# Cross-attention of a small decoder in pairs of chunks, and a norm of batch 1 among the experts of batch 0 in two parts

## The diff under test

The items of cross-attention are taken in pairs of chunks, the two chunks in turn for each tile of tokens. The turned rest keys of the four heads of a pair lie in one tile of 128 rows, two heads in each half, so one turn (with 32 of the 128 columns for each head) serves two items, and the rest product of each chunk reads its own row half. The value products of a pair go to two banks. Turns of the 128 keys are made for two items at once. The rest values are laid out to match, by four products of 256 columns and four copies in place of two of 512. In the first mixture the norm of batch 1 is begun behind expert 0 and ended behind expert 1, the residual of batch 1 is added after it, and PE takes the turn and the logits of batch 1 one expert later. In the causal attentions one output copy and the addition of the projection of batch 0 stand somewhat earlier.

```diff
@@ -109,7 +109,7 @@
 
         vx = values_x[:, 0:NB * H * XD].rearrange("p (b n d) -> p b n d", b=NB, n=H)
 
-        vr = values_x[0:2 * RP, NB * H * XD:].rearrange("p (b c n) -> p b c n", b=NB, c=XC)
+        vr = values_x[:, NB * H * XD:NB * H * XD + NB * XC // 2 * P].rearrange("p (b c n) -> p b c n", b=NB, c=XC // 2)
         w1 = [sb("w1_l0", [P, E * F0 * P]), early[:].rearrange("p a n -> p (a n)")]
...
@@ -163,13 +163,13 @@
         xrs = sb("xrs", [P, 4, 2])
         flat = pT[:].rearrange("p a h n -> p (a h n)")
 
-        xpT = flat[:, 0:4 * TOK].rearrange("p (a h q) -> p a h q", a=2, h=2)
-        xrT = flat[0:2 * RP, 4 * TOK:6 * TOK].rearrange("p (a q) -> p a q", a=2)
-
-
-        xp = flat[:, 6 * TOK:6 * TOK + 8 * CTX].rearrange("p (a h k) -> p a h k", a=4, h=2)
-        xq = o_quad[:, 0:8 * RP].rearrange("p (a h k) -> p a h k", a=4, h=2)
-        xs = flat[:, 6 * TOK + 8 * CTX:6 * TOK + 12 * CTX].rearrange("p (a h k) -> p a h k", a=2, h=2)
+        xpT = flat[:, 0:8 * TOK].rearrange("p (a e h q) -> p a e h q", a=2, e=2, h=2)
+        xrT = flat[:, 8 * TOK:10 * TOK].rearrange("p (a q) -> p a q", a=2)
+        xp = flat[:, 10 * TOK:10 * TOK + 8 * CTX].rearrange("p (a h k) -> p a h k", a=4, h=2)
+        xs = flat[:, 10 * TOK + 8 * CTX:10 * TOK + 12 * CTX].rearrange("p (a h k) -> p a h k", a=2, h=2)
+        xq = [part.rearrange("p (t e h k) -> p t e h k", t=NT, e=2, h=2)
+              for part in (o_quad[:, 0:TOK], flat[:, 10 * TOK + 12 * CTX:11 * TOK + 12 * CTX])]
+        xo_bank = (bank[7], bank[6])
 
 
...
@@ -313,9 +313,11 @@
                         last = mm(o[:], ctxT[:, at:at + P], wv_x[:, 512 * c:512 * c + 512],
                                   start=True, stop=True)
                     elif kind == "rest":
-                        for h in range(2):
-                            last = mm(o[RP * h:RP * h + REM, :], ctxT[:, at + P:at + CTX], by_head[:, :, h, :],
-                                      start=True, stop=True)
+                        for e in range(2):
+                            for h in range(2):
+                                row = 2 * RP * e + RP * h
+                                last = mm(o[row:row + REM, 0:TOK // 2], ctxT[:, at + P:at + CTX], by_head[:, e::2, h, :],
+                                          start=True, stop=True)
                     elif kind == "keys1":
                         loaded(pe, "l1kv")
...
@@ -590,41 +592,50 @@
                                   kTx[r, b, c, :], start=True, stop=True)
                     last.then_inc(S("s_full"), 1)
 
-                def transposes(i):
-
-                    g = XC * NT * b + i
-                    t = i % NT
-                    if b and i == 0:
+                def transposes(k):
+
+                    g = XC * NT // 2 * b + k
+                    if b and k == 0:
                         pe.wait_ge(sem("a2_v_ready"), 1)
                         pe.wait_ge(sem("a2_v_copied"), 1)
-                    pe.wait_ge(S("p_normed"), g + 1)
-                    if g % 2 == 0 and g >= 4:
-                        pe.wait_ge(S("pT_ready"), g // 2 - 1)
-                    if t == 0 and g >= 4:
-                        pe.wait_ge(S("rT_ready"), g // NT)
-                    o = bank[4 + g // 2 % 2]
-                    for hh in range(2):
-                        at = (2 * (g % 2) + hh) * P
-                        last = tr(o[:, at:at + P], xp[:, g % 4, hh, 0:P], ident)
-                    if g % 2:
-                        last.then_inc(S("pT_full"), 1)
-                    last = tr(bank[6][0:2 * RP, t * P:t * P + P], xq[:, g % 4].rearrange("p h k -> p (h k)"), ident)
+                    if g >= 2:
+                        pe.wait_ge(S("pT_ready"), g - 1)
+                    for e in range(2):
+                        pe.wait_ge(S("p_normed"), 2 * g + e + 1)
+                        for hh in range(2):
+                            at = (2 * e + hh) * P
+                            last = tr(bank[4 + g % 2][:, at:at + P], xp[:, (2 * g + e) % 4, hh, 0:P], ident)
+                    last.then_inc(S("pT_full"), 1)
+
+                def turn_rest(pair):
+
+                    g = XC // 2 * b + pair
+                    if g:
+                        pe.wait_ge(S("oT_ready"), 2 * g)
+                    for t in range(NT):
+                        last = tr(bank[6][:, t * P:t * P + P], xq[g % 2][:, t].rearrange("p e h k -> p (e h k)"), ident)
                     last.then_inc(S("rT_full"), 1)
 
-                def values(c, part):
-
-
-                    g = XC * b + c
-                    if part == 0:
-                        pe.wait_ge(S("pT_ready"), 2 * g + 2)
+                def values(pair, e):
+
+                    g = XC // 2 * b + pair
+                    if e == 0:
+                        pe.wait_ge(S("pT_ready"), NT * (g + 1))
                         if g:
-                            pe.wait_ge(S("oT_ready"), g)
-                    if part < 2:
-                        mm(bank[7][XD * part:XD * part + XD, :], vx[:, b, 2 * c + part, :],
-                           xpT[:, g % 2, part, :], start=True, stop=True)
+                            pe.wait_ge(S("oT_ready"), 2 * g - 1)
                     else:
                         pe.wait_ge(S("rT_ready"), g + 1)
-                        mm(bank[7][:], vr[:, b, c, :], xrT[:, g % 2, :], start=False, stop=True,
+                    for hh in range(2):
+                        mm(xo_bank[e][XD * hh:XD * hh + XD, :], vx[:, b, 2 * (2 * pair + e) + hh, :],
+                           xpT[:, g % 2, e, hh, :], start=True, stop=True)
+
+                def rest_values(pair):
+
+                    g = XC // 2 * b + pair
+                    pe.wait_ge(S("rT_ready"), g + 1)
+                    for e in range(2):
+                        r = slice(2 * RP * e, 2 * RP * e + 2 * RP)
+                        mm(xo_bank[e][:], vr[r, b, pair, :], xrT[r, g % 2, :], start=False, stop=True,
                            skip_group_check=True).then_inc(S("o_full"), 1)
 
                 n = XC * NT
...
@@ -639,12 +650,16 @@
                         keep_busy(4 if i == 8 else 2, bank[7])
                     if i == n + 5:
                         keep_busy(4, bank[0])
-                    if 4 <= i < n + 4:
-                        transposes(i - 4)
-                    for part, delay in enumerate((9, 9, 10)):
-                        c, r = divmod(i - delay, NT)
-                        if r == 0 and 0 <= c < XC:
-                            values(c, part)
+                    if i >= 5 and i % 2 and i < n + 5:
+                        transposes((i - 5) // 2)
+                    pair, r = divmod(i - 12, 8)
+                    if 0 <= pair < XC // 2:
+                        if r == 0:
+                            turn_rest(pair)
+                        if r in (1, 2):
+                            values(pair, r - 1)
+                        if r == 3:
+                            rest_values(pair)
                 loaded(pe, "wo_x")
                 keep_busy(3, bank[0])
                 pe.wait_ge(S("oT_ready"), XC * (b + 1))
...
@@ -821,9 +836,9 @@
                         hidden(3, g)
                     if 1 <= g <= E:
                         down(3, g - 1)
-                    if g == 3:
+                    if g == 4:
                         turn_z(3, 1)
-                    if g == 4:
+                    if g == 5:
                         pe.wait_ge(zT_ready, zt_index(3, 1) + 1)
                         logits(3, 1)
                     if g == E + 5:
...
@@ -1118,7 +1134,7 @@
                     g = n * b + i
                     act.wait_ge(S("max_done"), g + 1)
                     if g >= 4:
-                        act.wait_ge(S("rT_full"), g - 3)
+                        act.wait_ge(S("pT_full"), g // 2 - 1)
                     for hh in range(2):
                         last = af(xp[:, g % 4, hh, 0:CTX], xs[:, g % 2, hh, :], ACT.Exp,
                                   bias=xneg[:, g % 2, hh:hh + 1], scale=-1.0,
@@ -1128,13 +1144,12 @@
                 def copy_pT(k):
 
                     g = n // 2 * b + k
+                    pair, t = divmod(g, NT)
                     act.wait_ge(S("pT_full"), g + 1)
-                    if g >= 4:
-                        act.wait_ge(S("o_full"), g // 2 - 1)
-                    at = g % 2 * 2 * P
-                    nc.scalar.copy(xpT[:, g // 2 % 2, :, at:at + 2 * P].rearrange("p h (t q) -> p t h q", t=2),
-                                   bank[4 + g % 2][:].rearrange("p (t h q) -> p t h q", t=2, h=2))\
-                        .then_inc(S("pT_ready"), 1)
+                    if t == 0 and pair >= 2:
+                        act.wait_ge(S("o_full"), 2 * (pair - 1))
+                    nc.scalar.copy(xpT[:, pair % 2].rearrange("p e h q -> p (e h) q")[:, :, t * P:t * P + P],
+                                   bank[4 + g % 2][:].rearrange("p (e q) -> p e q", q=P)).then_inc(S("pT_ready"), 1)
 
```

(77 more changed lines are left out.)

## The computation

```python
def cross_attention(q, k, v, mask, Wq, Wk, Wv, Wo, bo):   # 16 heads of 64, 154 keys
    qh, kh, vh = heads_split(q @ Wq), heads_split(k @ Wk), heads_split(v @ Wv)
    dots = einsum('bhid,bhjd->bhij', qh, kh) * 64 ** -0.5
    dots = where(mask[:, None], -finfo.max, dots)
    out = einsum('bhij,bhjd->bhid', softmax(dots, -1), vh)
    return merge_heads(out) @ Wo + bo

x = x + cross_attention(layernorm(x), ctx, ctx, mask, ...)
y = layernorm(x)                                          # then y = y + attention(layernorm(y))
z = layernorm(y) * ln2_w
x = x + y + sum over the best 2 of 8 experts of gate_e * (gelu(z @ w1_e) @ w2_e)
```

## The kernel as it stood

| | before |
|---|---|
| median of 3 executions | 627.96 us |
| lowest, highest | 627.88, 633.66 us |
| the profiled execution's own time | 633.63 us |
| its span in the profile | 631.8 us |
| mean granted clock of PE | 0.976 |
| PE busy | 568.0 us (90%) |
| DVE busy | 345.0 us (55%) |
| ACT busy | 369.0 us (58%) |
| GpSimd busy | 113.8 us (18%) |

### Its profile

One profiled execution on the slowest core, in us unless ns is written; L12 is line 12 of the kernel. 1 busy time (PEld: TensorE's weight loads), 2 busy tenths in 40 slices (PEclk: granted clock), 3 DMA queues, 4 the chain that ended last, 5 costly groups with the idle time before them and its releaser, 6 DMA issues. The chain is left out here.

```text
span 631.8 us, 12118 instructions
## 1 busy us (share of the span) xinstructions
PE 568.0 (90%) x4222; PEld 339.3 (54%) x4235; DVE 345.0 (55%) x1573; ACT 369.0 (58%) x875; POOL 113.8 (18%) x208
## 2 busy tenths in 40 slices
PE   8897988989998978988898888979997999999998
PEld 4534343444443644445544443656683577777777
DVE  6777774846563366735677766556526362414112
ACT  3767785747773267733788777425663756335431
POOL 4277000003552145621340000000001000000000
PEclk9998897999998999999799999889999999999999
DMA  6700000000000000005300000000000000000000
GB/s 211 221 1 2 1 3 1 2 1 2 2 1 1 0 2 1 2 1 185 84 2 3 2 2 2 0 2 2 1 0 2 0 1 2 1 0 18 1 0 18
DMA packets 9596, 12.27 MB, mean 19 GB/s; under 512 B 2360, under 2 KB 7104, under 8 KB 9280
## 3 DMA queue, kind: packets, MB, share of 16 engines
q1 hardware_dynamic: 9536, 11.50, 5.9%
HBM read 10.97 MB, written 0.52 MB: 18 GB/s over the span
## 5 line engine op out<-in xcount | busy, mean ns | idle before, releaser
L1646 DVE CUSTOM_DVE_ANT_0 rest<-bank,con 128x128 bf16<-128x128 f32 (+3 forms) x256 | 112.8, 487 | 50.0 <-PE bank L424 43.7
L1053 ACT ACTIVATE pT<-bank 128x512 f32<-128x512 f32 (+1 forms) x192 | 91.4, 535 | 21.2 <-PE bank L442 21.0
L1835 DVE SCALAR_TENSOR_TENSOR x<-bank,gate,x 128x128 f32<-128x128 f32 x128 | 36.2, 345 | 99.8 <-PE bank L706 99.3
L1176 ACT ACTIVATE wide<-bank,cols 128x512 f32<-128x512 f32 x64 | 42.8, 687 | 39.3 <-PE bank L689 39.2
L1123 ACT ACTIVATE pT<-pT,xneg 128x154 f32<-128x154 f32 x128 | 53.0, 416 | 17.8 <-DVE xneg L1718 14.6
L706 PEld LDWEIGHTS bank<-values_x,wide 128*128 128x128 f32 x512 | 59.4, 192 | 6.2 <-issue 6.2
L706 PE MATMUL bank<-values_x,wide 128*128 128x128 f32 x512 | 59.6, 275 | 0.0
L424 PE MATMUL bank<-qkT 64*128 64x128 bf16 (+3 forms) x256 | 54.4, 309 | 5.7 <-DVE top L1646 1.9
L1423 POOL TENSOR_TENSOR ln_r<-ln_var,ln_pow 128x4 f32<-128x4 f32 x12 | 12.2, 1014 | 261.1 <-DVE ln_var L1468 261.1
L689 PE MATMUL bank<-zT,early 128*128 128x512 f32 x128 | 57.8, 594 | 0.0
L1718 DVE CUSTOM_DVE_ANT_0 pT<-bank,mask 128x154 f32<-128x154 f32 x128 | 35.1, 312 | 30.8 <-PE bank L589 30.3
(11 more groups left out here) (270 smaller groups left out, 987.2 us busy)
## 6 DMA issues: line engine op xcount, KB each, us to landing
early<-in_we SPq DMA_DIRECT2D x1, 2048.0 KB, 8.3
w_l<-in_w SPq DMA_DIRECT2D x1, 1024.0 KB, 6.7
x<-in_x SPq DMA_DIRECT2D x2, 256.0 KB, 3.3
early<-in_xWk SPq DMA_DIRECT2D x1, 512.0 KB, 5.9
early<-in_xWv SPq DMA_DIRECT2D x1, 512.0 KB, 7.0
early<-in_xWq SPq DMA_DIRECT2D x1, 512.0 KB, 8.2
early<-in_xWo SPq DMA_DIRECT2D x1, 512.0 KB, 8.0
con<-in_con SPq DMA_DIRECT2D x1, 384.0 KB, 3.5
```

What stands on the lines that cost most here:

```text
L1053: af(pT[:, g % 3, hh, at:at + w], bank[4 + m % 3][:, 0:w], ACT.Exp)\
L1176: ins = af(hT[:, m % 8, :], bank[2 + m % 4][:], ACT.Silu, bias=be1[:, f:f + 1])
L1646: v.tensor_tensor_reduce(s_scr[:, i % 2, 0:w], bank[1 + n_item % 3][:, 0:w], causal[:, TOK - w:TOK], 1.0, LOWEST, ALU.add, ALU.max, top[:, ...
L1835: ins = v.scalar_tensor_tensor(dst, o[:, t * P:t * P + P], gate[:, b, t, e:e + 1], dst, ALU.mult, ALU.add)
```

## Timing with the edit

| | before | after |
|---|---|---|
| median | 628.53 us (4 executions) | 608.29 us (4 executions) |
| lowest, highest | 627.88, 633.66 us | 606.39, 609.68 us |
| the profiled execution: own time, span | 633.63, 631.8 us | 609.68, 607.9 us |
| mean granted clock of PE | 0.976 | 0.980 |

The account below looks back on a forecast made before the run. PE was taken to bound cross-attention, and a run of DVE work to hold up PE in the experts. 628 - 5 (cross-attention) - 4 (experts) = 619 us, tipped to 618.5 by uncounted gains; range 611 to 626.

Parts of the forecast that it names:

- Cross-attention, -5 us net: Cross-attention, bounded by PE: less PE work shortens the stage until ACT's 1.16 us an item; net -5 us.
- Rest products, -5 us: Cross-attention: eight of sixteen rest products go, about 9 us, counted as 5 because scores already ran in the free half.
- Rest turns, -3 us for 32 of them: Cross-attention: 32 of 64 rest turns go, at a third of a record's 0.273 us each, 3 us.
- The longer end of each batch, +3 us: Cross-attention: two value products and two copies behind each batch's last turn, not one; 1.5 us a batch, 3 in all.
- The first mixture, -4 us: Experts: residual and root leave the DVE run PE waits for, another hidden and down fill PE's gap; -4 us, clock uncounted.
- Elsewhere, nothing net: Four smaller rest copies, larger clearing and an earlier output copy: +0.5 and -0.5 us, nothing net.
- The way to the other side: Cross-attention: paired turns make ACT, DVE and PE wait, 19 us lost, about 638 us; slower by over 1% given 0.08.

## Review

### Why the prediction was wrong

The forecast was 618.5 us, 9.5 us less, in a range of 611 to 626. The kernel took 608.3, 20.2 us less (ratio 0.966, interval 0.960 to 0.972). The direction and the bounding engine were right. The step that failed is the net of cross-attention, 5 us where about 13 came: its later value products were charged 3 us at the batches' ends, which didn't come, and given nothing at their starts, where about 5 us went.

**The main cause of the outcome.** The first mixture gave 5 to 6 us, the causal attentions 1 to 2, and about 13 are left for cross-attention. Its batch 0, from the first scores to batch 1's query products, took 62.8 us in the kernel before with only the norm split and 56.2 after, both at full clock: 6.6 us in each of two batches. The larger part, 4.3 us, is work that PE no longer does; the rest comes with the new order.

- PE does less for the same items. In the steady stretch two chunks took 12.30 us of PE's time line before and 10.56 after, with about as much waiting in both (0.96 and 1.04 us). With rest products in one row half, turns made item by item and each rest turn made twice, all in the kernel after, two chunks took 12.13 us again, and batch 0 up to the query products 60.5: 4.3 of the 6.6 us.
- The value products start four items later. Before, a batch's first twelve items also carried value products, a rest product and eight rest turns, and took 13.7 us; after they took 11.15, and 11.2 with the three savings of PE put back. In batch 1, at full clock both times, they took 18.2 us before and 15.6 with the turns made item by item. One pair of rest products has moved behind the last scores instead, where PE waits in any case: that stretch took 19.0 us in both. No run moved the value products alone; that the later start gives these 2.3 to 2.6 us a batch rests on the timelines and on what the savings of PE left over.

**Cross-attention, -5 us net: the step that failed.** It was made of three terms.

- Rest products, -5 us (9 for eight products, cut since scores already ran in the free half). Putting both products of a pair into one row half made a pair 0.85 us longer in the steady stretch, but only two of a batch's four pairs stand ahead of later scores, and batch 0 took 2.0 us more. If batch 1 is the same, that is 4 us for both. Cutting the 9 was right, and 5 was about right, by a wrong count: it took all eight pairs to gain.
- Rest turns, -3 us for 32 of them. The price was right: leaving out half of them in the kernel before took 0.18 us off a chunk for two turns, and 3.7 us off the kernel (interval 1.0 to 6.4). What was missed is the price of a set: by the timelines two turns take 0.37 us, three 0.47, four 0.59 and eight 1.02, so a set costs about 0.15 us besides 0.11 a turn, and a pair of chunks went from eight sets to five. It is a small term: with the turns made item by item again batch 0 took 0.6 us more, about 1 us for both. The Trainium skill, TensorEngine Tiling (Array Packing), Key Properties, says that a change of the tiling mode drains the engine. The trace agrees that something is paid at each set, 0.15 us; how much of it is a drain no run here shows.
- The longer end of each batch, +3 us. It didn't come: from the last scores of batch 0 to the next query products it took 19.0 us after, and 19.0 in the kernel before with only the norm split, both at full clock; behind batch 1 it was 17.6 and 17.6. The same shift takes 2.6 us off the first twelve items of a batch, 5 us for both, and the sum had no term for it. This is the largest error, 8 us between the charge and what came.

**The first mixture, -4 us.** The mechanism was right: PE stood idle for 4 us behind one run of DVE work, and after the change it is busy all of 56.8 us. Only the size was off, because the clock was left out on the ground that other executions may lack its fall. They have it: in every profiled kernel with the old norm, four of them, the clock fell to between 0.58 and 0.65 in the four microseconds behind the gap. With the norm put back alone, that was the only fall in the stage; it took 62.6 us, with 4.0 us of idle time and 1.9 us of clock missing, against 56.8. Such a fall belongs to the gap and should have been counted with it. The stage's clock holds other falls too: before the change it also stood at 0.59 around the stage's start, and two kernels with the split norm and no idle time had 0.97 and 0.98 there for such a fall. By the kernel's time, the norm split alone gave 6.4 us (interval 2.3 to 10.4).

**Elsewhere, nothing net.** The earlier output copy and addition were worth about 1.6 us in the second causal attention (108.5 us with them put back, 106.9 with them), unresolved in the kernel's time.

**The way to the other side** was that turns in pairs would make the engines wait for one another, 19 us lost. Nothing of the kind came: with the turns made item by item the scores of batch 0 took 38.1 us, with the turns in pairs 37.2, both at full clock; the kernels took 0.964 and 0.966 of the time before, the same within the intervals of 0.6%.

**What stays open.** In batch 1 part of the gain goes back to the clock: its scores took 48.6 us at a clock of 0.86 in the profile of after and 44.0 at 1.00 with the turns made item by item. All four executions of after had a mean clock of 0.980 to 0.983, and three of four with the turns item by item 0.992, at 605.6 to 606.0 us. Whether the turns in pairs make the clock fall, and how, isn't shown. The lower clock would explain why putting back one saving of PE alone can't be seen in the kernel's time, but no run proves it. Where the mean clock was the same, 0.992, the kernel took 605.6 to 606.0 us with the turns item by item and 611.5 and 612.8 with all three savings put back (the kernel before took 626.0 at that clock on both chips), so that rest products and rest turns together show as about 6 us.

### What to carry to other kernels

When work is moved later, look at both ends: at the place that it leaves, where the engine may be busy, as well as at the place where it lands, where the engine may wait in any case. Where an in-order engine bounds a stage, count its time line by starts, from one repeat to the next, and count only the repeats that something behind them still waits for: here two of four. When a gap in PE's work is closed, look at the clock just behind it in the trace before, and count what it missed together with the gap. A saving can be hidden when it is undone alone; put several back together, and judge by the stage at full clock, not by the whole kernel.

### What the runs showed of the hardware

- Two products of 64 x 512 in fp32 in different row halves took 0.96 us together. A single one had already shared the array with scores: in the kernel before, the next item's score records started between the product's two passes, and product and scores together took 1.32 us, with the scores alone 0.46. So a half left free by one product was not idle, and giving it a second product gains less than a whole one. The Trainium skill, TensorE: Matmul & The Clock Gate, Part 3, says that products in different row groups run at the same time; the traces agree: with both products in one half a pair of chunks took 0.85 us more.
- The granted clock fell to 0.50, 1.2 GHz, behind stretches of 4 us with PE busy 2.5 and 2.1 us, and stayed at 1.00 behind one with 2.5. Busy time in one stretch alone didn't tell which it would be.
- Behind the gap of the first mixture the clock fell in every kernel that had the gap. Before the change:

```profile
413.00:417.00 4.00, 0.45 (x5) 0.26 (x3) 2.64 (x15) 0.00 (x0) 1.01 (x1) 1.00 0.00 0
417.00:421.00 4.00, 3.52 (x8) 1.69 (x9) 1.46 (x5) 1.18 (x2) 0.00 (x0) 0.65 0.01 4
421.00:425.00 4.00, 4.00 (x28) 3.35 (x27) 1.49 (x6) 0.60 (x1) 0.00 (x0) 0.93 0.00 0
```

With the norm put back in the kernel after:

```profile
392.00:396.00 4.00, 0.10 (x1) 0.00 (x0) 2.67 (x13) 0.00 (x0) 1.01 (x1) 0.99 0.00 0
396.00:400.00 4.00, 3.88 (x9) 2.22 (x10) 1.10 (x5) 1.18 (x2) 0.00 (x0) 0.58 0.02 4
```

PE was all but idle at a full clock for 4 us, and the products that then came ran at 0.65 and 0.93, or at 0.58: the price of a gap stands behind it, where PE looks busy.
